# Attention and depthwise convolution: softmax sums in pairs of heads on GpSimd, two sum buffers, shorter sum groups, two-step value products, and a new order of work

**Profiler page.** The page is one execution under the profiler, slowest core; times in us unless marked ns, Lnnn a source line. Parts: engine busy times, 40 slices in busy tenths (PEclk is TensorE's granted clock), DMA queues, the critical chain, the costliest instruction groups (busy, mean ns, idle before and its releaser), DMA issues.

```text
span 650.4 us, 8854 instructions; the slowest of 8 cores (638.3 to 650.4 us)
## 1 busy us (share of the span) xinstructions
PE 580.9 (89%) x2896; PEld 353.2 (54%) x2896; DVE 526.0 (81%) x845; ACT 291.1 (45%) x526; POOL 431.7 (66%) x413
## 2 busy tenths in 40 slices
PE   0689999998899999998999998887889998898997
PEld 0477545543345544453567454333335766567997
DVE  4948998798987989787686778997897968977774
ACT  1511355554555565553455643554446546511221
POOL 4500195783986889797384784795978979923650
PEclk9978888876688999997999997998889999998999
DMA  8053470006300070005300002600000010020001
GB/s 243 10 123 72 117 176 2 3 16 146 82 11 9 18 179 17 18 19 118 78 1 16 4 17 57 139 3 17 18 1 2 2 49 16 36 98 32 1 34 66
DMA packets 19490, 33.54 MB, mean 52 GB/s; under 512 B 6964, under 2 KB 8564, under 8 KB 19444
## 3 DMA queue, kind: packets, MB, share of 16 engines
q1 hardware_dynamic: 17700, 30.62, 19.3%
q10 hardware_dynamic: 1744, 2.36, 1.1%
HBM read 7.78 MB, written 3.15 MB: 17 GB/s over the span
## 4 chain that ended last, share of the span: by engine, by line
PE 54%; DVE 30%; issue 7%; DMA 3%; POOL 3%; ACT 2%; SPq 0%; DVEq 0%; ACTq 0%; POOLq 0%
DVE halfmax L1170 10%; PE score_t L766 10%; PE side L743 10%; PE acc_o L781 9%; DVE probsum L558 8%; PE side L840 6%; PE side L731 4%; PE side L715 4%; PE side L877 2%; DVE zw L601 2%; PE side L817 2%; DMA rden<-kp 1%; PE acc_d L797 1%; DMA y_first<-in_x 1%; DVE xn_lo L1147 1%
## 5 line engine op out<-in xcount | busy, mean ns | idle before, releaser
L943 ACT ACTIVATE probs<-score_t 128x512 f32<-128x512 f32 x384 | 214.7, 598 | 187.4 <-PE score_t L766 184.3
L558 POOL TENSOR_TENSOR probsum<-probsum,probs 128x512 f32<-128x512 f32 x210 | 291.8, 1421 | 8.9 <-ACT probs L943 8.8
L1170 DVE TENSOR_REDUCE halfmax<-side 128x1 f32<-128x512 f32 x384 | 245.2, 678 | 45.7 <-PE side L743 45.2
L743 PE MATMUL side<-kp,qp 96*128 96x512 f32 x384 | 165.2, 455 | 26.6 <-DVE halfmax L1170 23.0
L766 PE MATMUL score_t<-qp,kp 97*128 97x512 f32 x384 | 159.3, 456 | 5.1 <-ACT probs L943 5.0
L766 PEld LDWEIGHTS score_t<-qp,kp 97*128 97x128 f32 x384 | 76.8, 204 | 114.1 <-ACT probs L943 70.9
L743 PEld LDWEIGHTS side<-kp,qp 96*128 96x128 f32 x384 | 79.3, 207 | 79.5 <-DVE halfmax L1170 59.7
L781 PE MATMUL acc_o<-probs,v 128*32 128x512 f32 x768 | 114.3, 671 | 0.0
L558 POOL TENSOR_TENSOR probsum<-probs 128x512 f32<-128x512 f32 x35 | 49.7, 1446 | 84.6 <-ACT probs L943 47.4
L558 DVE TENSOR_TENSOR probsum<-probsum,probs 128x512 f32<-128x512 f32 x78 | 96.3, 1240 | 0.5 <-ACT probs L943 0.5
L1033 POOL TENSOR_TENSOR attn<-attn,rden 128x512 f32<-128x512 f32 x12 | 16.7, 1389 | 48.5 <-DMA rden<-kp 42.6
(11 more groups left out here) (160 smaller groups left out, 708.4 us busy)
## 6 DMA issues: line engine op xcount, KB each, us to landing
qp<-stage SPq DMA_DIRECT2D x72, 128.0 KB, 2.4
kp<-zw SPq DMA_DIRECT2D x72, 128.0 KB, 2.4
rden<-kp SPq DMA_DIRECT2D x11, 256.0 KB
attn<-in_x SPq DMA_DIRECT2D x4, 512.0 KB, 4.3
y_first<-in_x SPq DMA_DIRECT2D x3, 512.0 KB, 6.3
out_y<-y_first SPq DMA_DIRECT2D x3, 512.0 KB, 2.6
v<-in_x SPq DMA_DIRECT2D x3, 512.0 KB, 5.5
out_y<-v SPq DMA_DIRECT2D x3, 512.0 KB, 2.6
```

The lines of the kernel that those rows point to most:

```text
L558: e.tensor_tensor(total, before, probs[:, u % PROB_RING, j, :], ALU.add).then_inc(done, 1)
L743: pe.matmul(ps[:], qp[0:3 * D, s, t // MT, j, t % MT * P:(t % MT + 1) * P], kp[0:3 * D, s, j, keys * QN:(keys + 1) * QN], start=True, stop ...
L943: act.activation(probs[:, u % PROB_RING, j, :], score_t[k % 2][:], ACT.Exp, scale=SCALE).then_inc(exp_done, 1)
L1170: dve.tensor_reduce(halfmax[:, half, col, keys:keys + 1], side[BANK["smax", a, k]][:], AX.X, ALU.max).then_inc(smax_read, 1)
```

**Timings so far.**

| | before |
|---|---|
| time, median of 3 runs | 655.96 us (654.29 to 656.99) |
| time of the profiled execution | 652.16 us |
| its span, slowest core (all cores) | 650.4 us (638.3 to 650.4) |
| PE busy | 580.9 us, 89% |
| DVE busy | 526.0 us, 81% |
| ACT busy | 291.1 us, 45% |
| POOL busy | 431.7 us, 66% |
| mean granted TensorE clock, slowest core | 0.914 |

**Task.**

```python
def _gn(v, G=32, eps=1e-5):                      # group norm over (C/32, H, W)
    g = v.reshape(B_, G, C_ // G, H_, W_)
    return ((g - mean(g)) / sqrt(var(g) + eps)).reshape(v.shape)

def _L0_conv_ref(x, qkv_w, proj_w, proj_b):      # 12 heads of 32, N = 1024 tokens
    qkv = jnp.einsum('bnc,oc->bno', xt, qkv_w)
    attn = jnp.einsum('bhnd,bhmd->bhnm', q, k) * SCALE
    attn = jax.nn.softmax(attn, axis=-1)
    out = jnp.einsum('bhnm,bhmd->bhnd', attn, v)
    out = jnp.einsum('bnc,oc->bno', out, proj_w) + proj_b

def _L1_conv_ref(x, weight_coord, radius, weights):
    kernels = _make_kernels(weight_coord, radius, weights)   # 384 kernels of 11x11, each a sum of 4 weighted tents
    out = lax.conv_general_dilated(x, kernels[:, None], padding 5, feature_group_count=384)

x = x + _L0_conv_ref(_gn(x), L0_conv_qkv_w, L0_conv_proj_w, L0_conv_proj_b)   # x: (16, 384, 32, 32) float32
x = x + _L1_conv_ref(_gn(x), L1_conv_weight_coord, L1_conv_radius, L1_conv_weights)
```

**Modification.**

- The running sums are taken over two heads at once (128x1024), all on GpSimd, until step 84, and from then on all on VectorE.
- The sum of a half is cut into groups of steps listed in `DEN_GROUPS`, and each group is multiplied by ones separately: 30 such products in place of 12. A second sum buffer lies in `y_first` until step 43.
- The products with the values are issued for two steps together, at every even step.
- For the second image the normalisation goes to ScalarE and the low-part subtractions (`xn_rest`, `attn_rest`) to GpSimd; half of the weighting for the convolution goes from VectorE to ScalarE.
- The packing transfers and the one that repeats the reciprocals are placed or issued head by head. The output projection is cut into pieces of three matmuls, and all side work has new places in the order.

```diff
-DEN_OF = 8
-DEN_LAG = 2
+ADD_HEADS = 2
+DEN_GROUPS = [(4, 2, 2)] * 5 + [(4, 4)] * 3 + [(4, 2, 2)] * 2 + [(4, 4), (8,)]
...
-WINDOW_BANKS = ((0, 3, 1), (0, 4, 5, 1))
+WINDOW_BANKS = ((0, 3), (0, 4, 5, 1))
...
+SECOND_SUM = 43
+DEN_FIRST = [KT * x + sum(sizes[:n]) for x, sizes in enumerate(DEN_GROUPS) for n in range(len(sizes))]
+DEN_LAST = [first - 1 for first in DEN_FIRST[1:]] + [LAST - 1]
+DEN_IN = [w for w, (first, last) in enumerate(zip(DEN_FIRST, DEN_LAST)) for _ in range(first, last + 1)]
+
+
+SUM_HOMES = [w % 2 if DEN_LAST[w] < SECOND_SUM else 0 for w in range(len(DEN_FIRST))]
+DEN_AT = [last + (3 if last < SECOND_SUM else 2) for last in DEN_LAST]
+
+
+def sum_free(w):
+
+    same = [v for v in range(w) if SUM_HOMES[v] == SUM_HOMES[w]]
+    return same[-1] + 1 if same else 0
...
+def on_dve(b, i):
+
+    return b == 0 and i == 0
...
-        for done in (c - 2,) if c < CHUNKS - 1 else (c - 2, c - 1, c):
+        for done in (c - 1,) if c < CHUNKS - 1 else (c - 1, c):
...
+def pool_adds(u):
+
+    if u in DEN_FIRST:
+        return 0
+    return HG // ADD_HEADS if u < DVE_ADDS_FROM else 0
+
+
+def dve_adds(u):
+
+    return 0 if u in DEN_FIRST else HG // ADD_HEADS - pool_adds(u)
+
+
+DVE_ADDS_FROM = LAST - STEPS + 4
+
+POOL_ADDS = [sum(pool_adds(t) for t in range(u)) for u in range(LAST + 1)]
+DVE_ADDS = [sum(dve_adds(t) for t in range(u)) for u in range(LAST + 1)]
...
-        done, summed = u - PV_LAG, u - DEN_LAG
         head = [[("scores", u, j)] if u < LAST else [] for j in range(HG)]
-        product = [("pv", done)] if 0 <= done < LAST else []
-        if product and done % KT == KT - 1:
-            product.append(("copy_acc", done // KT))
-        den = [("den", min(summed, LAST - 1) // DEN_OF)] if (
-            summed > 0 and summed % DEN_OF == DEN_OF - 1 or u == LAST + PV_LAG - 1) else []
-        add = [("add", u)] if u < LAST and u % DEN_OF else []
+        product = []
+        if u % PV_LAG == 0:
+            for done in range(max(u - PV_LAG, 0), u):
+                product += [("pv", done)] + ([("copy_acc", done // KT)] if done % KT == KT - 1 else [])
+        den = [("den", w) for w, at in enumerate(DEN_AT) if at == u]
+        add = [("add", u)] if u < LAST and u not in DEN_FIRST else []
         jobs, queue = [], sorted(side[u], key=lambda entry: entry[0])
-        for piece, until in zip((head[0], head[1], product, head[2], head[3], den + add), UNTIL):
+        for piece, until in zip((head[0], head[1], product + den, head[2], head[3], add), UNTIL):
...
-UNTIL = (0, .25, .25, .5, .8, 1)
+UNTIL = (.25, .5, .5, .75, 1, 1)
+OUT_LAG = .25
+Y_FIRST = 46.5
+DEN_EARLY = .3
 V_FIRST = 4
-RECIP_STEPS = 3
-PACK_STEPS = 4
+RECIP_STEPS = (3.5, 5)
+PACK_APART = 1
 MAX_AHEAD = MAX_UNITS + 8
-MAX_END = 2
-QK_AHEAD = 26
-X_LATE = 1
-X_STATS, X_STATS_STEPS = 1, 9
-X_NORM_STEPS = 6
+MAX_EXTRA = 8
+QK_STEPS = {2: (4.5, 12.5), 3: (22, 32), 4: (38, 43.2), 5: (54.5, 59.5)}
+X_STATS = (0.5, 7)
+X_NORM = (13, 21.5)
+V_SECOND = (43.3, 50.5)
+PROJ_STEPS = ((50.5, 54.5), (60.5, 64.5))
+CONV_FROM = LAST - STEPS + 4
...
+        sums = [probsum[:, 0],
+                y_first[:].rearrange("p t n -> p (t n)")[:, 0:HG * QN].rearrange("p (j q) -> p j q", j=HG)]
...
-        attn_second = (xn_hi, xn_lo)
+        attn_second = (w_hi[:, :, 0:TOK], w_lo[:, :, 0:TOK])
...
+        def add_up(e, u, n, done):
+
+            heads = slice(ADD_HEADS * n, ADD_HEADS * (n + 1))
+            total = sums[SUM_HOMES[DEN_IN[u]]][:, heads, :]
+            e.wait_ge(exp_done, u * HG + ADD_HEADS * (n + 1))
+            if u - 1 in DEN_FIRST:
+                if sum_free(DEN_IN[u]) > 0:
+
+                    e.wait_ge(den_done, sum_free(DEN_IN[u]))
+                if SUM_HOMES[DEN_IN[u]] == 1 and 1 not in SUM_HOMES[:DEN_IN[u]]:
+                    e.wait_ge(xn_full, XN_PARTS)
+                    e.wait_ge(xn_lo_ready, XN_PARTS)
+                before = probs[:, (u - 1) % PROB_RING, heads, :]
             else:
 
-                wait_summed(e, u - 1, j)
+                wait_summed(e, u - 1, ADD_HEADS * n)
                 before = total
-            e.tensor_tensor(total, before, probs[:, u % PROB_RING, j, :], ALU.add).then_inc(done, 1)
+            e.tensor_tensor(total, before, probs[:, u % PROB_RING, heads, :], ALU.add).then_inc(done, 1)
...
-            def pack(a):
+            def pack(a, j):
                 sp.wait_ge(lo_ready, 4 * (a + 1))
                 if a >= 2:
 
                     sp.wait_ge(st_full, STEPS * HG * (a - 1))
-                for j in range(HG):
-                    for to, at, part in PLACES:
-                        blocks = slice(D * at, D * at + D)
-                        src = stages[to == "k"][D * j:D * j + D, part, :]
-                        if to == "q":
-                            dst, src = qp[blocks, a % 2, :, j, :], src.rearrange("d (h n) -> d h n", h=QC)
-                        else:
-                            dst = kp[blocks, a % 2, j, :]
-                        sp.dma_start(dst.bitcast(F32), src.bitcast(F32)).then_inc(packed[j], 16)
+                for to, at, part in PLACES:
+                    blocks = slice(D * at, D * at + D)
+                    src = stages[to == "k"][D * j:D * j + D, part, :]
+                    if to == "q":
+                        dst, src = qp[blocks, a % 2, :, j, :], src.rearrange("d (h n) -> d h n", h=QC)
+                    else:
+                        dst = kp[blocks, a % 2, j, :]
+                    sp.dma_start(dst.bitcast(F32), src.bitcast(F32)).then_inc(packed[j], 16)
...
-                sp.dma_start(rden[:], den_rows.unsqueeze(1).to_broadcast([HG, D, QN])).then_inc(den_back, 16)
+                for j in range(HG):
+                    sp.dma_start(rden[D * j:D * j + D, :], den_rows[j:j + 1].unsqueeze(1).to_broadcast([1, D, QN])).then_inc(den_back, 16)
...
-                per_half = KT // DEN_OF
-                t, last = w % per_half, DEN_OF * w + DEN_OF - 1
-                for j in {pool_heads(last) - 1, HG - 1}:
-                    wait_summed(pe, last, j)
+                x, last = DEN_LAST[w] // KT, DEN_LAST[w]
+                wait_summed(pe, last, HG - 1)
                 if w == 0:
                     wait_read(pe, DEN_BEFORE)
-                elif t == 0:
-                    pe.wait_ge(den_copied, w // per_half)
+                elif DEN_FIRST[w] % KT == 0:
+                    pe.wait_ge(den_copied, x)
                 for j in range(HG):
-                    mm = pe.matmul(acc_d[D * j:D * j + D, :], ones_s[:], probsum[:, w % SUM_RING, j, :], start=(t == 0),
-                                   stop=(t == per_half - 1), tile_position=(0, D * j))
+                    mm = pe.matmul(acc_d[D * j:D * j + D, :], ones_s[:], sums[SUM_HOMES[w]][:, j, :], start=(DEN_FIRST[w] % KT == 0),
+                                   stop=(last % KT == KT - 1), tile_position=(0, D * j))
...
+            def weigh(b, c):
+                wait_weigh(act, b, c)
+                for p in range(POOL_POINTS, POINTS):
+                    rows, zw_p, scale, shift_p = weighed(b, c, p)
+                    act.activation(zw_p, rows, ACT.Identity, bias=shift_p, scale=scale).then_inc(act_weighed, 1)
...
+            def normalise(b, at):
+
+                if b == 0:
+                    return
+                ct, h = xn_order(b)[at]
+                half = slice(h * QN, (h + 1) * QN)
+                act.wait_ge(gn_step[0], GN_LINKS[0] * b + shift_done(b, 0))
+                if ct == 0 and h == 0:
+                    act.wait_ge(x_again, 16)
+                act.activation(full_xn(b, ct)[:, half], raw_x(b, ct)[:, half], ACT.Identity, bias=shift[0][:, 0:1],
+                               scale=rstd[0][:, 0:1]).then_inc(xn_full, 1)
...
+            def xn_rest(b, at):
+
+                if b == 0:
+                    return
+                ct, h = xn_order(b)[at]
+                half = slice(h * QN, (h + 1) * QN)
+                pool.wait_ge(xn_hi_ready, XN_PARTS * b + at + 1)
+                pool.tensor_tensor(xn_lo[:, ct, half], full_xn(b, ct)[:, half], xn_hi[:, ct, half].bitcast(F32),
+                                  ALU.subtract).then_inc(xn_lo_ready, 1)
+
+            def split_attn(b, qc, g):
+
+                pool.wait_ge(attn_hi_ready, ATTN_PARTS.index((b, qc, g)) + 1)
+                if b == 0:
+
+                    pool.wait_ge(qk_full, 4 * (ALL - 1))
+                else:
+                    pool.wait_ge(proj_full, CT * QC)
+                pool.tensor_tensor(attn_part(b, qc, g, True), attn_half(qc, g), attn_part(b, qc, g, False).bitcast(F32),
+                                  ALU.subtract).then_inc(attn_lo_ready, 1)
```

More of the change, by code:

```diff
@@ L96, in window_count, with var_read, shift_done, maxima @@
     return (CT * b + ct) * WINDOWS_CT + w + 1
-GN_LINKS = [7, 8]
-MEAN_READ, VAR_READ, VAR_DONE = 2, 5, 6
+SECOND_SUM = 43
[7 more added lines that the diff above has]
+    return same[-1] + 1 if same else 0
+GN_LINKS = [6, 6]
+MEAN_READ = 2
+def on_dve(b, i):
```

(67 more changed lines are left out.)

274 lines of the change are left out of this document (144 added, 130 removed).

**Estimate beforehand.** VectorE (maxima 10%, sums 8% of the chain) and TensorE were taken to bound the attention steps in turn. 656 - 40 - 5 - 5 + 20 + 5 = 631, lowered to 628 us for fewer products on the chain; range 605 to 655.

**After the run.** New time over old: 0.9515, so faster.

| | before | after |
|---|---|---|
| time, medians of 4 runs each | 656.48 us (654.29 to 657.91) | 624.44 us (621.75 to 624.78) |
| ratio, 95% interval | | 0.9515 (0.9467 to 0.9562) |
| span of the profiled execution, slowest core (all cores) | 650.4 us (638.3 to 650.4) | 622.3 us (612.1 to 622.3) |
| first to last exponential, slowest core | 75.0 to 567.4 us | 74.7 to 541.9 us |
| DVE busy | 526.0 us | 383.3 us |

The change makes the kernel about 32 us faster. Of the 28.1 us by which the profiled spans differ, 25.2 lie between the first and the last exponential (492.4 against 467.2 us), so the gain is made in the attention steps. The experiments ran in other sessions, on two chips, where the kernel before took 647 to 655 us.

A forecast was written before the change was run, and what follows sets the result against it.

The forecast's parts named there:

- 40 us from the sums: Attention steps until step 84: moving running sums off VectorE removes 40 of their 52 us on the chain.
- 5 us from the other moves off VectorE: Weighting for the convolution and low parts: moving them off VectorE gives perhaps 5 us more.
- 20 us, then 3 taken off, for 18 more products with ones: TensorE: 18 more products at 1.15 us cost about 20 us; fewer lie on the chain, so 631 becomes 628.
- 5 us from pairing the value products: Products with the values, issued for two steps together: about 5 us saved.
- 5 us lost to GpSimd: Steps with adds: 5 us lost because the probability ring and steps without adds do not always absorb GpSimd's additions.
- the tail: The convolution's tail is held by TensorE, 46.09 of 50 us busy at full clock, and stays.
- The 5.7 us of additions that I gave a step: GpSimd in a step with adds: two adds of 1024 columns, each twice 1416 ns as a bound.
- my 5.05: Length of an attention step, 5.05 us, from 294 maxima in 360 us at about 4.125 a step.
- The way to the other side: GpSimd, with four heads a step and low parts, holds back ScalarE's exponentials: about 668 us; chance of slower 0.12.
- the ring: Three probability tiles in the attention steps; through it GpSimd's late sums could hold back ScalarE's exponentials.

**Why the prediction was right, and where its sum was not.**

The prediction said 628 us, between 605 and 655, mainly because VectorE is relieved of its part of the running sums and TensorE then no longer waits for the maxima. Measured were 624.4 us against 656.5. The direction, the size, the place and the relief of VectorE as the cause hold; most terms of the sum do not, and their errors cancelled, so that 628 lies so near to 624.4 is luck. The numbers below that come from a kernel changed in one part were measured in other sessions on two chips. On one the kernel before took 649.0 us and the kernel after 615.0, 34 us apart. On the other only the kernel before was run beside the changed kernels, at 647.3 us, so a loss found there is given as a span: against 615.0 us, and by the ratios to the kernel before.

**The main cause.** The kernel became faster because in the attention steps VectorE does little more than the maxima: with the change TensorE's waits for maxima fell from 82.7 to 12.8 us, and VectorE's busy time by 143 us. That it is VectorE's occupied time was shown by giving it back work: one head's sum per step on VectorE again cost 12.6 to 15 us (627.6 against 615.0 us), and 75 us of idle work in its place, on which nobody waited, cost 12.0 to 14.6 us (627.0 us). Putting the second image's normalisations and the low-part subtractions back on VectorE made the profiled span of the same core 11.1 us longer (617.9 against 606.8 us), of which some 3 may be the difference between the chips.

**A part of the gain that the prediction had no term for: TensorE's clock.** A wait of TensorE costs more than its own length where the granted clock falls with it. In the kernel before with only the sums moved, TensorE waited 9.8 us for one maximum, until 302.6 us, the clock was 0.50 of full (1.2 GHz) from 297 to 310 us, and a score product averaged 670 ns there and 434 ns before the wait. The clock of the cores, over all executions used, was 0.957 (median) in the kernel before and 0.985 in the kernel after on the same chip; it was 0.928 with only the sums moved, and 0.972 in the kernel after with idle work on VectorE, on the other chip, where the kernel before had 0.954. As an estimate: if only the levels of full and half clock occur, 0.957 of 641 us is 55 us at 1.2 GHz, and 0.985 of 608 us is 18 us. If TensorE's work held the kernel throughout these 37 us and took twice as long, the clock makes up to 18 of the 34 us. No run separates it from the waits themselves.

**The relief does not stand alone.** With nothing changed in the kernel before but the sums moved to GpSimd in pairs of heads, it took 660 to 666 us where it had taken 649, 2% more. GpSimd then adds with few pauses, and VectorE's remaining SBUF work is held while it does: one subtraction of about 0.7 us took 11.0 us, and the waits for maxima grew to 106.5 us. The change takes most of that work off VectorE too, and its short sum groups give GpSimd pauses; that the pauses help against the long holds is likely, but no run shows it by itself. With groups of eight steps put back into the kernel after, it took 620.6 to 622.8 us, about 7.6 more than 615.0, but there TensorE waited for GpSimd's sums (21.3 us in that trace).

**40 us from the sums: too large.** I took VectorE's sums for 8% of the chain, 52 us, and called 40 of them gone. Undone by itself this part is worth 12.6 to 15 us of the 34. A line's share of the chain was no measure here of what removing it gives: once a line is shorter, other work of the same steps can hold them. And moved alone it gave a loss.

**5 us from the other moves off VectorE: too small.** The term was for the weighting and the low parts. The subtractions, with the normalisations that it did not name, are worth 8 to 11 us by the profile of one core; such pieces of 0.5 to 0.7 us take up to 2.6 us beside GpSimd's additions. The weighting, 48.0 us of VectorE's time before and none after, was not put back by any run. At the price of the idle work, a sixth to a fifth, it would be worth 8 to 10 us, as an estimate.

**20 us, then 3 taken off, for 18 more products with ones: wrong sign in its net.** The price of a product was right (192 records for 27.5 us, 1.15 us per eight), but undoing the short groups made the kernel 7.6 us slower. I had not counted what fewer additions, 91 us of GpSimd's time, give back.

**5 us from pairing the value products: not there.** With products issued step by step again the kernel took 610.5 us, 1.8 to 4.4 less than with pairs, a difference that the intervals do not settle. The waits for exponentials fell by pairing, by 15.3 us, but gaps before the products grew by 16.5 us.

**5 us lost to GpSimd, and the tail.** The 5.7 us of additions that I gave a step were a bound from additions with VectorE adding beside them; two heads at once took 2.38 us, so 4.75 us a step. A step of the kernel before lasted 5.13 us (492.4 us for 96), not my 5.05. ScalarE's exponentials waited for GpSimd's sums for 0.7 us in the profiled execution of the kernel after, so nothing shows this loss. The tail behind the last exponential stayed, as I said: 83.0 us before and 80.4 after.

**The way to the other side was real.** I named GpSimd, overloaded by four heads a step, and 668 us. In this change it does not come: adding heads singly, 0.36 us dearer in each of 56 steps, so 20 us of GpSimd's time, cost only 4 to 6 us, with intervals that overlap. In the kernel before with the sums alone moved the time did rise to 660 to 666 us, but by another path than I gave: not the exponentials behind the ring, whose waits for GpSimd's sums came to 2.4 us in that trace, but VectorE held by GpSimd.

**What stays open.** The parts undone singly give 12.6 to 15, 8 to 11 and 7.6 us; they act on each other and are no sum. The weighting and the positions of the projections, the packing and the reciprocals were not tried by themselves. One part of the new order costs time: with the old places of side work within a step the kernel after took 606.4 and 606.6 us, 8 us less.

**What to carry to other kernels.**

Before work is moved to GpSimd, look at what VectorE still does in SBUF beside it, for this work may stand still as long as GpSimd runs without a pause; move both, and try shorter runs of GpSimd's work. Test an engine's occupied time by adding idle work of known length: here 75 us of it cost 12 us (14.6 by the ratios), where the chain's share of 8%, 52 us, had promised far more. Read the granted clock of each kernel beside its waits: a kernel in which TensorE waits less can also run at a higher clock. A bundle that gains may hold parts that lose; undo each once.

**What the runs showed of the hardware.**

- A VectorE subtraction of 128x512 in SBUF took 0.68 us at best and 11.02 us while GpSimd made five additions of 128x1024 back to back; a one-input normalisation 0.53 us at best and 8.20 us while GpSimd made three, after a shorter piece. VectorE's reductions from PSUM kept their 0.68 us throughout, and a VectorE reduction of 1152 columns from SBUF took 1.34 us beside them.
- GpSimd's addition of 128x512 took 1278 ns with VectorE adding nothing, 1421 ns on average (1282 in the median) where VectorE added beside it, and two heads at once 2380 ns.
- VectorE's addition of 128x512 took 670 to 1859 ns in the kernel before, 1240 on average.
- Around the end, at 302.6 us, of a wait of 9.8 us TensorE's granted clock was 0.50, from 297 to 310 us, and a score product averaged 670 ns against 434 ns at full clock. The cores' clock was 0.944 to 0.965 in the kernel before, 0.972 to 0.994 in the kernel after and 0.920 to 0.934 with only the sums moved, all on one chip.
